# A vision tower's tokeniser: the next group's statistics and normalisation take other slots in the order of VectorE and TensorE

## What was changed

`stats` on TensorE moves from slot 5 to slot 2. On VectorE `stats_sums` moves from slot 2 to slot 0, `stats_small` from 5 to 3, `normalise` from 6 to 4, and the layer-norm statistics of the tokens move from slots 4, 5, 7 to 5, 6, 7. Within its slot, `stats_small` now stands ahead of the fill's product with gamma. `normalise_edges`, ScalarE's order and all the instructions themselves stay.

```diff
@@ TensorE, group
                 for k in range(8):
                     if tr:
                         transpose_fill(g, par, k)
-                    if k == 5 and stat:
+                    if k == 2 and stat:
                         stats(g + 1)
                     if 1 <= k <= GPAIRS * PTILES // 2 and y:
                         y_tiles(g - 1, 1 - par, k - 1)
@@ VectorE, group
                 for k in range(8):
-                    if k == 2 and stat:
+                    if k == 0 and stat:
                         stats_sums(g + 1, 1 - par, u)
+                    if k == 3 and stat:
+                        stats_small(g + 1)
                     if tr:
                         scale_fill(g, par, k)
                     if k in (3, 4, 6, 7) and y:
                         tokens_out(g - 1, (3, 4, 6, 7).index(k))
-                    if k == 5 and stat:
-                        stats_small(g + 1)
-                    if k in (4, 5, 7) and y:
-                        ln1_stats(g - 1, (4, 5, 7).index(k))
-                    if k == 6 and stat:
+                    if k == 4 and stat:
                         normalise(g + 1, 1 - par)
+                    if k in (5, 6, 7) and y:
+                        ln1_stats(g - 1, (5, 6, 7).index(k))
                 if y:
                     ln1_stats(g - 1, 3)
                 if stat:
```

## What the kernel has to compute

```python
concat = jnp.concatenate((x, lu, ru, ld, rd), axis=1)          # x and four shifts by 4 pixels
mean = jnp.mean(concat, axis=(1, 2, 3), keepdims=True)
var = jnp.var(concat, axis=(1, 2, 3), keepdims=True)
normed = (concat - mean) * jax.lax.rsqrt(var + EPS)
normed = normed * gamma[None] + beta[None]
y = jax.lax.conv_general_dilated(normed, W, window_strides=(8, 8), padding='VALID', ...)
y = y + b[None, :, None, None]
...
h = jnp.concatenate([cls_tok, y], axis=1)     # 170 tokens per image
h = h + attention(layernorm(h))
h = h + experts(layernorm(h))
```

## The kernel as it stood

| | |
|---|---|
| median of 3 runs | 1101.02 us (1099.37 to 1101.52) |
| the profiled execution: time, span | 1102.52 us, 1100.7 us |
| TensorE busy over the span | 867.5 us (79%) |
| VectorE busy over the span | 830.4 us (75%) |
| ScalarE busy over the span | 590.1 us (54%) |
| 184.50 to 208.10 us, one group: TensorE, VectorE busy | 20.17 us, 19.18 us of 23.60 us |
| granted TensorE clock 160.94 to 165.60 us | 0.50 |
| granted TensorE clock 165.60 to 171.70 us | 0.90 |
| granted TensorE clock 171.70 to 180.20 us | 1.00 |
| granted TensorE clock 180.20 to 184.50 us | 0.93 |

### One profiled run, no edit

One profiled execution on the slowest core, in us unless ns is written; L12 is line 12 of the kernel. 1 busy time (PEld: TensorE's weight loads), 2 busy tenths in 40 slices (PEclk: granted clock), 3 DMA queues, 4 the chain that ended last, 5 costly groups with the idle time before them and its releaser, 6 DMA issues.

```text
span 1100.7 us, 28765 instructions
## 1 busy us (share of the span) xinstructions
PE 867.5 (79%) x7760; PEld 728.5 (66%) x7761; DVE 830.4 (75%) x3196; ACT 590.1 (54%) x1536; POOL 483.7 (44%) x501
## 2 busy tenths in 40 slices
PE   1578788872988888888888887259999999999900
PEld 1468788871666666665666665249999999899900
DVE  1488887757467777777777776519999999999956
ACT  0211211002688887888888875227676777677600
POOL 4000000008015444555444555517778887787720
PEclk9988888985799999999999997569999999999955
DMA  6463342015001111111111111273222222222259
GB/s 128 67 99 51 58 67 29 1 28 182 12 22 43 43 38 38 47 43 41 42 38 38 44 44 47 58 233 99 75 79 76 75 78 77 70 77 76 68 217 392
DMA packets 69290, 83.73 MB, mean 76 GB/s; under 512 B 12307, under 2 KB 53958, under 8 KB 69114
## 3 DMA queue, kind: packets, MB, share of 16 engines
q1 hardware_dynamic: 54378, 55.08, 20.2%
q0 software_dynamic: 12416, 22.50, 6.5%
q10 hardware_dynamic: 2448, 5.57, 1.3%
HBM read 48.30 MB, written 35.71 MB: 76 GB/s over the span
## 4 chain that ended last, share of the span: by engine, by line
DVE 34%; PE 32%; issue 15%; ACT 7%; DMA 6%; POOL 2%; DVEq 2%; SPq 1%; ACTq 0%; POOLq 0%
PE ps L660 7%; DVE arena L1298 5%; DVE arena L992 4%; DMA arena<-y_tokens 3%; DVE arena L1089 3%; PE ps L776 3%; DVE arena L1319 3%; PE ps L712 3%; PE ps L747 2%; DVE arena L1308 2%; PE ps L789 2%; PE ps L803 2%; PE ps L773 2%; DVE arena L1103 2%; DVE arena L1095 2%
## 5 line engine op out<-in xcount | busy, mean ns | idle before, releaser
L553 POOL DMA_INDIRECT x_slots<-arena x192 | 198.0, 1031 | 243.8 <-ACT arena L1424 178.5
L589 POOL DMA_INDIRECT y_tokens<-arena x184 | 184.2, 1001 | 46.3 <-issue 46.3
L891 PE MATMUL ps<-arena 128*128 x1472 | 181.6, 277 | 0.0
L1536 ACT ACTIVATE arena<-ps,b_t 128x256 f32<-128x256 f32 x368 | 155.4, 472 | 46.6 <-PE ps L882 33.4
L891 PEld LDWEIGHTS ps<-arena 128*128 128x128 f32 x1472 | 172.6, 193 | 1.7
L660 PE MATMUL ps<-wt,arena 128*128 128x128 f32 x960 | 132.5, 301 | 7.2 <-DVE h L1014 7.2
L660 PEld LDWEIGHTS ps<-wt,arena 128*128 128x128 f32 x960 | 127.0, 215 | 9.0 <-DVE arena L992 5.0
L1406 ACT ACTIVATE arena<-ps 128x340 f32<-128x340 f32 (+3 forms) x224 | 96.1, 456 | 63.2 <-PE ps L797 30.9
L712 PE MATMUL ps<-arena,wproj 128*128 128x340 f32 x256 | 95.0, 496 | 21.7 <-ACT arena L1439 20.2
L880 PE MATMUL ps<-arena 128*128 128x256 f16 x368 | 101.6, 276 | 5.2 <-DVE arena L1267 3.5
L881 PE MATMUL ps<-arena 128*128 128x256 f16 x368 | 101.5, 276 | 0.0
(11 more groups left out here) (203 smaller groups left out, 1813.1 us busy)
## 6 DMA issues: line engine op xcount, KB each, us to landing
arena<-x_slots SPq DMA_DIRECT2D x92, 130.0 KB
arena<-y_tokens SPq DMA_DIRECT2D x17, 640.0 KB, 14.8
h<-h_rows SPq DMA_DIRECT2D x1, 5440.0 KB, 17.1
out<-h ACTq DMA_DIRECT2D x17, 320.0 KB, 8.9
arena<-x_in SPq DMA_DIRECT2D x64, 84.5 KB
arena<-x_in SPq DMA_DIRECT2D x64, 78.0 KB
h_rows<-h SPq DMA_DIRECT2D x32, 128.0 KB
x_slots<-arena POOLq DMA_INDIRECT x192
```

Source lines behind the costliest of these rows:

```text
L553: pool.indirect_dma_start(xs_dram, bass.IndirectOffsetOnAxis(ap=slot_i[par][0:rows, t, k:k + 1], axis=0), row[par][0:rows, k, t, :], None) ...
L589: pool.indirect_dma_start(y_dram, bass.IndirectOffsetOnAxis(ap=y_id[n % 2][:, k:k + 1], axis=0), y_sl[n % 2][:, k, :], None, bounds_check= ...
L891: ins = pe.matmul(ps[6 + m][:, 128 * k:128 * k + 128], hid[m][:, c, 128 * k:128 * k + 128], w2_sb[:, bass.ds(e, 1), c, :].rearrange("p o n ...
L1536: act.activation(hid[m][:, c, :], ps[2 + 2 * m + c // 2][:, SLOT * (c % 2):SLOT * (c % 2) + SLOT], ACT.Relu, bias=b1_t[:, bass.ds(e * FC + ...
```

## A guess before measuring

The tokeniser was taken as bound by TensorE up to fill 4, then VectorE. +0.72 - 0.45 = +0.27 us per group, +1.6 us over six, with a possible start saving and clock loss, gave 1102.8 us, range 1099.0 to 1110.0 us.

## Measured

The edit hardly moved the run time (+0.37%).

The changed kernel takes 1105.36 us (median of 18 runs, 1103.32 to 1109.16) against 1101.06 us before (18 runs, 1098.83 to 1104.56). The ratio is 1.0037 with a 95% interval of 1.0028 to 1.0047: slower by about 4.3 us.

What follows compares the result with a forecast made beforehand.

Steps and rivals of the forecast that it cites:

- the four statistics matmuls: TensorE, now ahead of fill 4: claimed to delay that fill, adding 0.72 us per steady group.
- the variance: Three short VectorE operations, claimed to leave its stretch behind fill 4, saving about 0.45 us per group.
- The structure: Steady tokeniser group of 23.58 us: 10.73 us of TensorE's order up to fill 4 plus 12.85 us of VectorE.
- TensorE's 2.65 us of waiting for the normalisation: Idle time before fill 0, claimed to be off the path and only to move to the token addition wait.
- The forecast for a steady group: Steady tokeniser group: +0.72 us for matmuls less 0.45 us for variance, +0.27 us, over six groups +1.6 us.
- Within 0.2%: Outcome for the whole kernel: time changes by no more than 0.2%; chance 0.45.
- slower by over 0.2%: Outcome for the whole kernel: time rises by more than 0.2%; chance 0.40.
- The 0.5 us that the start was to save: Start: the change may save 0.5 us there.
- The term of the sums: VectorE's earlier sums: end about 0.9 us earlier, about when TensorE is ready for the statistics; no cost added.
- The clock term: TensorE's longer unbroken pause may bring the full clock back later, perhaps 0.1 to 1 us per group.
- the strongest way to the other side: First product keeps full clock, saving over 2 us per group with the next; ends near 1098.5 us; faster outcome 0.15.

## Looking back

### Why the time rose, and where the forecast was right and wrong

The main cause: in every tokeniser group VectorE waits for the transposes of fill 4, and the change puts the four statistics matmuls ahead of that fill on TensorE. From the first of them to the next product is 0.80 us in a steady group (0.72 us were forecast), 4.75 us over the six groups that have them. VectorE gets back only the variance, 0.48 us a group. Shown by four runs:

- With these matmuls done twice the kernel before did not change (1102.18 us, ratio 1.0006, 0.9978 to 1.0034). The changed kernel went to 1119.22 us (ratio 1.0153), and its three groups with an undisturbed clock grew by 0.8 to 1.0 us. What it lost beyond that is slow-clock time in the other three and a later start.
- With the sums and these matmuls alone moved to the front, the kernel took 1110.79 us (ratio 1.0081), worse than the whole change: the variance is back in VectorE's later stretch (12.88 us against 12.40 us), and in two groups the product behind the statistics took 4.1 us instead of 2.48 us.
- With the matmuls behind fill 4, and a pair's layer-norm statistics ahead of VectorE's product of fill 5, the kernel took 1097.76 us (ratio 0.9963) though it still had the early sums and a single pause of 3.75 to 3.85 us. Part of that is luck with the clock, but its groups with a slow first product took 10.23 to 10.82 us up to the end of fill 4 against 11.37 to 11.45 us in the changed kernel.

Point by point:

**The structure was right.** The forecast was that a group is TensorE's order up to fill 4 plus VectorE's work behind it, and that TensorE's 2.65 us of waiting for the normalisation were off the path. After the change that wait is gone and TensorE waits 4.07 us for the token addition instead of 0.89 us. The forecast for a steady group was +0.27 us, and 23.58 us became 23.85 us. That exact hit is partly luck: two effects that the sum left out, below, cancel in that group, and the six groups grew by -0.01 to 0.58 us. Together they grew by 1.98 us, where +1.6 us were forecast; the last group, left out of the sum, added 1.33 us. Over the whole kernel 1102.8 us were forecast and 1105.36 us measured: about +1.8 us against +4.3 us, the right way, and inside the range of 1099 to 1110 us, but well short in size. "Within 0.2%" had the highest chance, 0.45; what came, slower by over 0.2%, had 0.40. The 0.5 us that the start was to save did not come: the first product starts at 68.12 us in both.

**The term of the sums was put at nothing.** The sum was built on one late group, with the step "they end about 0.9 us earlier, about when TensorE is ready for the statistics". They end only about 0.7 us earlier. In five groups the statistics start 5.18 to 5.26 us after the first product, with a wait of 0.19 to 0.25 us for the sums; before, the second product started there after 4.80 to 4.95 us. That delay is 1.61 us over the five groups. The second product ran better for it in four of them, 2.48 us against 2.53 to 2.99 us, so that over all six its time fell by 1.14 us. Nothing comes back in the two first groups, where it had taken 2.42 us before. With the matmuls one slot later, behind fill 3, no wait for the sums was left and a steady group still took 23.90 us, so there the delay is free.

**The clock term was guessed, not derived.** "0.1 to 1 us per group" was for a later return of the full clock. In the first group the first product took 4.23 us against 3.98 us, and the statistics start 0.26 us later than the second product did. In the last group with transposes, which has no statistics, it took 4.61 us against 3.81 us, and fill 4 came 0.95 us later. That the change did this isn't shown: in the order of before, with the statistics matmuls done twice, the same product also took 4.61 us and fill 4 ended 10.85 us after its start, later than the 10.19 us of the changed kernel. In the five groups between, the first products took 4.60 to 4.64 us in both. The changed kernel with the statistics doubled had one of 3.62 us behind a whole pause of 4.08 us. What sets the moment at which the clock falls and returns stays open.

**A term was missing.** In that same last group one pair's layer-norm statistics now stand behind the product of fill 5 instead of ahead of it, and VectorE waits 0.29 us for the fill; the stretch behind fill 4 grew by 0.38 us. Two more kernels with that order, the matmuls behind fill 3 or fill 4, took 10.77 and 10.78 us in it, and three with a pair's layer-norm statistics ahead of that product 10.38 to 10.39 us. The same wait, 0.62 us, was what spoiled the first version with the matmuls behind fill 4 (1105.75 us, ratio 1.003).

The terms add up to the measured end of the tokeniser in the two profiled executions: +4.75 (matmuls) +1.61 (sums, five groups) +0.26 (slower first product, first group) -1.14 (second product at a better clock) +0.95 and +0.38 (last group) -3.49 (VectorE's stretch in the six others) = +3.32 us, against 249.28 - 245.97 = +3.31 us. They cut these two traces into parts and don't prove the cause of each. Of the -3.49 us the variance explains 0.46 to 0.48 us a group. In two groups VectorE's stretch had been 0.3 us longer before, and so it was in the same two groups of the two other kernels with the variance behind the product of fill 5; why is open. The remaining 1 us up to the 4.3 us between the medians isn't assigned.

The forecast named as the strongest way to the other side that the first product keeps the full clock. It kept it in no group.

The Trainium skill, "TensorE: Matmul & The Clock Gate", Part 1, says that throttled is the default state, that activity releases the throttle, and that this clock gate knows two levels only. The traces agree: 0.50 in a first product behind a pause of some 4 us, 1.00 in the busy stretch behind it. A mean between them holds both: in the kernel with the sums and the statistics matmuls alone moved, the first product of 3.93 us at 190.84 us has a mean of 0.62, with 0.50 up to 193.60 us and 1.00 from 193.90 us on. The falls of the clock within a busy stretch, told below, are not covered by what is cited here.

### What to carry to other kernels

Where two engines take turns within a period, find the instruction for which the trailing engine waits last (here fill 4), and count what stands ahead of it on the engine that it waits for. Work moved ahead of that point costs its full time even if the engine has idle time later in the period; removing that later idle time gains nothing. Behind that point, check that the other engine still has enough to do until the next hand-over, since a delay of 0.8 us there made a new wait of 0.62 us until one independent piece of work of 1 us was put in front of it.

### What the runs showed of the hardware that was not expected

- The granted clock can fall again right after it came back. With the statistics matmuls doubled, a product behind them ran at a mean clock of 0.69, though TensorE had been busy for 1.60 of 1.64 us before it. With the sums and these matmuls alone moved to the front, there was a wait of 1.06 us for the sums and then one set of those matmuls, and the next product ran at 0.58 and took 4.10 us instead of 2.48 us. Such a group is 1.3 to 1.7 us longer than the others of the same kernel that kept the clock. It happened in two of six groups of each of these kernels.
- The fall does not come with the idle time's start. In the changed kernel's pause from 182.34 to 186.41 us the granted clock is 1.00 up to 183.50 us, 0.96 over the next 1.00 us and 0.50 from 184.50 us. So a fall within a busy stretch may belong to idle time before it; no run here settles that.
- The record of the granted clock can miss half speed. In the first group with the statistics doubled it says 1.00 from 71.57 to 86.50 us, where two products took 4.63 and 4.61 us, the time of half clock elsewhere. The durations are the safer guide.
- How early a product starts and how fast it runs trade against each other while the clock is on its way back: 2.85 us when it started 4.94 us after the first product, 2.48 us when it started 6.06 us after. The two kernels with these starts came to nearly the same steady group, 23.90 and 23.85 us.
